# Expert outputs of a mixture of experts added in DRAM instead of being stored per slot and gathered, with six weight buffers instead of four

### Which function is being tuned?

```
x = layernorm(x + attention_and_ffn_stack(x))   # 4 layers, 2048 x 1024 a core
xf = x.reshape(T, D)                            # T = 2048 tokens, D = 1024
shared = silu(xf @ Ws_up) @ Ws_down
aff = xf @ centroids.T                          # E = 64 experts
_, idx = top_k(aff + expert_biases, 8)
w = sigmoid(take_along_axis(aff, idx, axis=1)); w = w / (sum(w) + 1e-8)
cw = zeros(T, E).at[arange(T)[:, None], idx].add(w)
h = silu(einsum('td,edf->etf', xf, W_up))       # F = 512
y = einsum('etf,efd->etd', h, W_down)
routed = einsum('etd,te->td', y, cw)
x = layernorm(x + shared + routed)
```

### What does the change do?

The outputs are no longer stored per slot. Two sums `acc` in DRAM are cleared during layer 0. Each output is multiplied by its slot's gate while it is copied from PSUM; the gate comes with the token's row, whose width in `xn` grows from 2,048 to 2,304 bytes, and VectorE picks it out, one instruction a tile. An indirect DMA of GpSimd then adds the tile to the token rows of sum 0 or 1 (even and odd tiles); an add starts only when the one before it into the same sum has landed. Empty slots add to 128 spare rows, and gathers skip them. At the end 32 plain DMAs read the two sums. Streams and weight buffers go from 4 to 6, and TensorE runs half of the next tile's up before the transposes of the hidden rows and half after.

```diff
-NSTR = 4
-XRING = 8
+NSTR = 6
+XRING = 7
...
-    ys = nc.dram_tensor("ys", [NTILE * 128, D], F32).ap()
+    acc = [nc.dram_tensor("acc%d" % k, [T + 128, D], F32).ap()
+           for k in range(2)]
...
             for j in range(NTILE):
                 if j + 1 < NTILE:
-                    ex_up(j + 1)
+                    ex_up(j + 1, 0, 4)
                 ex_th(j)
+                if j + 1 < NTILE:
+                    ex_up(j + 1, 4, 8)
                 if j + 2 < NTILE:
                     ex_tx(j + 2)
                 ex_down(j)
...
+            def slot_gate(j):
+                s = tile_at(j)
+                dve.wait_ge(d_xi[j % XRING], 16 * (j // XRING + 1))
+                op = dve.scalar_tensor_tensor(
+                    sm(c0 + 64, 64), tile_row[:, 0:64], ex[:, s:s + 1],
+                    xs_cw(j), op0=ALU.is_equal, op1=ALU.mult,
+                    accum_out=gate[:, j:j + 1])
...
-                dve.tensor_copy(yv(j, 512, 1024), fbank(3 + 2 * (j % 2))
-                                ).then_inc(S.s_yD, 1)
+                dve.tensor_scalar(yv(j, 512, 1024), fbank(3 + 2 * (j % 2)),
+                                  gate[:, j:j + 1], None, op0=ALU.mult
+                                  ).then_inc(S.s_yD, 1)
...
+            def scatter(j):
+                gp.wait_ge(S.s_yA, j + 1)
+                gp.wait_ge(S.s_yD, j + 1)
+                if j >= 2:
+                    gp.wait_ge(d_sc[j % 2], 16 * (j // 2))
                 s = tile_at(j)
                 gp.indirect_dma_start(
+                    acc[j % 2], bass.IndirectOffsetOnAxis(
+                        dest[:, s:s + 1].bitcast(U32), 0), yv(j), None,
+                    compute_op=ALU.add).then_inc(d_sc[j % 2], 16)
...
             for j in range(NTILE):
                 if j + XRING < NTILE:
                     gp.wait_ge(S.s_tx, j + 1)
+                    gp.wait_ge(S.s_gate, j + 1)
                     gather(j + XRING)
+                scatter(j)
                 if j + NSTR < NTILE:
                     gp.wait_ge(S.s_y, j + 1)
                     fetch(j + NSTR)
-            for k in range(4):
-                gp.wait_ge(d_y[k], 16 * (NTILE // 4))
             gp.wait_ge(S.s_y, NTILE)
-            for n in range(NT * TOPK):
+            for k in range(2):
+                gp.wait_ge(d_sc[k], 16 * (NTILE // 2))
+            for n in range(2 * NT):
                 if n >= 16:
                     gp.wait_ge(S.s_cb, n - 15)
-                gp.indirect_dma_start(
-                    gv(n), None, ys, bass.IndirectOffsetOnAxis(
-                        slots[:, n:n + 1].bitcast(U32), 0)
-                ).then_inc(d_g[n % 16], 16)
+                t = n // 2
+                gp.dma_start(gv(n), acc[n % 2][t * 128:(t + 1) * 128, :]
+                             ).then_inc(d_g[n % 16], 16)
...
+            for k in range(2):
+                sp.dma_start(
+                    acc[k].rearrange("(t p) n -> p t n", p=128),
+                    zeros.unsqueeze(1).broadcast_to([128, NT + 1, 1024])
+                ).then_inc(S.d_zz, 16)
```

More of the change, by code:

```diff
@@ L29 @@
 NTILE = 192
-NSTR = 4
-XRING = 8
+NSTR = 6
+XRING = 7
+XW = 1152
 ORING = 16
@@ L65 @@
     "s_te", "s_xn", "s_cw", "s_rk", "s_ohp", "s_oht", "s_inv", "s_idx",
-    "d_cv", "d_wb0", "d_wb1", "d_wb2", "d_wb3",
-    "d_y0", "d_y1", "d_y2", "d_y3",
+    "d_cv", "d_cw", "s_gate", "s_zz", "d_zz",
+    "d_wb0", "d_wb1", "d_wb2", "d_wb3", "d_wb4", "d_wb5",
+    "d_sc0", "d_sc1",
     "s_tx", "s_xe", "s_u", "s_hs", "s_th", "s_he", "s_y", "s_yA", "s_yD",
     "s_cb", "s_nm", "s_fsq", "s_fpre", "s_fstd", "s_fmur", "d_o0", "d_o1",
-] + ["d_g%d" % k for k in range(16)] + ["d_xi%d" % k for k in range(8)] + [
+] + ["d_g%d" % k for k in range(16)] + ["d_xi%d" % k for k in range(XRING)] + [
     "d_xz%d" % k for k in range(6)]
@@ L110, in build_program @@
     wexp = nc.dram_tensor("wexp", [NE * 128, 8192], BF16).ap()
-    xn = nc.dram_tensor("xn", [T, D], BF16).ap()
-    ys = nc.dram_tensor("ys", [NTILE * 128, D], F32).ap()
+    xn = nc.dram_tensor("xn", [T, XW // 2], F32).ap()
+    acc = [nc.dram_tensor("acc%d" % k, [T + 128, D], F32).ap()
+           for k in range(2)]
     with ExitStack() as stack:
@@ L128, in build_program @@
         d_w2 = [S["d_w2_%d" % k] for k in range(4)]
-        d_wb = [S.d_wb0, S.d_wb1, S.d_wb2, S.d_wb3]
-        d_y = [S.d_y0, S.d_y1, S.d_y2, S.d_y3]
+        d_wb = [S["d_wb%d" % k] for k in range(NSTR)]
+        d_sc = [S.d_sc0, S.d_sc1]
         d_o = [S.d_o0, S.d_o1]
@@ L213, in build_program @@
         at = wk[:, 19464:20488]
+        zeros = wk[:, 18440:20488].bitcast(F32)
         def nb_v(u):
@@ L234, in lnix @@
             return (2 * i + which) * NT + t
-        wbuf = [slot(3, 0, 8192), slot(1, 0, 8192), slot(2, 0, 8192),
-                slot(0, 0, 8192)]
+        wbuf = [slot(3, 0, 8192), slot(1, 0, 8192), aT[:, 0:8192],
+                slot(2, 0, 8192), slot(0, 0, 8192), wk[:, 0:8192]]
         sig = slot(2, 0, 2048).bitcast(F32)
@@ L243, in build_program @@
         ge = slot(2, 4288, NTILE)[0:64, :]
-        ex = slot(2, 4480, 2 * NTILE).bitcast(F32)
-        same = slot(2, 4864, 2 * NTILE).bitcast(F32)
+        ex = wk[:, 20480:20864].bitcast(F32)
+        gate = wk[:, 20864:21248].bitcast(F32)
+        dest = wk[:, 21248:21632].bitcast(I32)
+        inv0 = smalls[:, 0:NTILE].bitcast(I32)
+        same = wk[:, 13312:13696].bitcast(F32)
         tpos_i = slot(2, 5248, 256).bitcast(I32)
@@ L256, in build_program @@
         k8 = wk[:, 23040:23296].bitcast(F32)
-        w8 = wk[:, 23296:23552].bitcast(F32)
         slots = wk[:, 23552:23808].bitcast(I32)
@@ L284, in oht, with xs_row, xs_cw @@
             return wk[:, o:o + NTILE].bitcast(F16)
+        xs_at = [aT[:, 12288:12288 + XW], aT[:, 12288 + XW:12288 + 2 * XW],
+                 aT[:, 12288 + 2 * XW:12288 + 3 * XW],
+                 wk[:, 16384:16384 + XW], wk[:, 16384 + XW:16384 + 2 * XW],
+                 wk[:, 22016:22016 + XW], wk[:, 22016 + XW:22016 + 2 * XW]]
         def xs_in(j):
-            o = (j % XRING) * 1024
-            return aT[:, o:o + 1024]
+            return xs_at[j % XRING][:, 0:1024]
+        def xs_row(j):
+            return xs_at[j % XRING].bitcast(F32)
+        def xs_cw(j):
+            return xs_at[j % XRING][:, 1024:1152].bitcast(F32)
         def xs_T(j, lo=0, hi=1024):
@@ L762, in ex_tx, with ex_up @@
                 mm.then_inc(S.s_tx, 1)
[L764 to L768, removed]
+            def ex_up(j, lo, hi):
+                if lo == 0:
+                    te.wait_ge(d_wb[j % NSTR], 16 * (j // NSTR + 1))
+                    te.wait_ge(S.s_xe, j + 1)
+                    if j >= 2:
+                        te.wait_ge(S.s_hs, j - 1)
                 wb = wbuf[j % NSTR]
-                for dt in range(8):
+                for dt in range(lo, hi):
                     mm = te.matmul(fbank(j % 2),
@@ L774, in ex_up @@
                                    start=(dt == 0), stop=(dt == 7))
-                mm.then_inc(S.s_u, 1)
+                if hi == 8:
+                    mm.then_inc(S.s_u, 1)
             def ex_th(j):
@@ L804, in tensor_program @@
             ex_tx(1)
-            ex_up(0)
+            ex_up(0, 0, 8)
             for j in range(NTILE):
                 if j + 1 < NTILE:
-                    ex_up(j + 1)
+                    ex_up(j + 1, 0, 4)
                 ex_th(j)
+                if j + 1 < NTILE:
+                    ex_up(j + 1, 4, 8)
                 if j + 2 < NTILE:
@@ L923, in attention @@
             def attention(i):
+                if i == 1:
+                    act.wait_ge(S.d_zz, 32)
                 for n in range(8):
@@ L963, in y_out @@
                 act.wait_ge(S.s_y, j + 1)
+                act.wait_ge(S.s_gate, j + 1)
                 if j >= 4:
-                    act.wait_ge(d_y[j % 4], 16 * (j // 4))
+                    act.wait_ge(d_sc[j % 2], 16 * ((j - 4) // 2 + 1))
                 elif j == 0:
                     act.wait_ge(S.s_idx, 1)
-                act.copy(yv(j, 0, 512),
-                         fbank(2 + 2 * (j % 2))).then_inc(S.s_yA, 1)
+                act.activation(yv(j, 0, 512), fbank(2 + 2 * (j % 2)),
+                               AF.Copy, scale=gate[:, j:j + 1]
+                               ).then_inc(S.s_yA, 1)
             act.wait_ge(S.s_cst, 1)
@@ L1310, in vector_program, with gates @@
                         "p (d n) -> p d n", d=8)).then_inc(S.s_te, 1)
+            def gates():
+                dve.wait_ge(S.s_sg, 2)
+                here(dve.tensor_tensor(CW, mk, sig,
+                                       op=ALU.mult))
+                cw3 = CW.rearrange("p (t n) -> p t n", t=NT)
+                here(dve.reduce_sum(sm(c0 + 128, NT), cw3, axis=AX.X))
+                here(dve.tensor_scalar(sm(c0 + 144, NT), sm(c0 + 128, NT), 1e-8,
+                                       None, op0=ALU.add))
+                here(dve.reciprocal(sm(c0 + 160, NT), sm(c0 + 144, NT)))
```

(100 more changed lines are left out.)

### Where does the old version spend its time?

The page is one execution under the profiler, slowest core; times in us unless marked ns, Lnnn a source line. Parts: engine busy times, 40 slices in busy tenths (PEclk is TensorE's granted clock), DMA queues, the critical chain, the costliest instruction groups (busy, mean ns, idle before and its releaser), DMA issues.

```text
span 5015.1 us, 68906 instructions; the slowest of 8 cores (4974.6 to 5015.1 us)
## 1 busy us (share of the span) xinstructions
PE 4124.6 (82%) x22548; PEld 1950.5 (39%) x22548; DVE 2225.4 (44%) x4199; ACT 1489.0 (30%) x3166; POOL 816.7 (16%) x895
## 2 busy tenths in 40 slices
PE   2998999899999989899989989996777777778700
PEld 1444444344444444444434444442333333334300
DVE  2564333666333556533345643444533333323267
ACT  3444122545311344421144432223111111112111
POOL 0000000000000000000000000002733333333275
PEclk9999999999999999999999999997999999999955
DMA  6666453372745166455317465601387876787798
GB/s 138 83 86 85 68 85 50 51 101 38 115 68 75 27 88 98 66 79 75 51 34 109 61 111 81 119 11 58 118 260 230 269 235 220 243 241 225 234 310 297
DMA packets 271554, 625.94 MB, mean 125 GB/s; under 512 B 35952, under 2 KB 135280, under 8 KB 262896
## 3 DMA queue, kind: packets, MB, share of 16 engines
q0 software_dynamic: 231472, 490.99, 50.3%
q1 hardware_dynamic: 39744, 130.54, 6.8%
HBM read 1011.62 MB, written 247.46 MB: 251 GB/s over the span
## 4 chain that ended last, share of the span: by engine, by line
PE 61%; DMA 13%; DVE 11%; issue 9%; ACT 4%; POOL 1%; DVEq 0%; SPq 0%; ACTq 0%; POOLq 0%
PE Pf L613 18%; PE Pf L640 17%; DMA wS<-wexp,wk 10%; PE Pf L360 5%; PE Pf L795 5%; PE Pf L771 5%; PE Pf L550 4%; PE Pf L368 3%; ACT wk L893 2%; DMA wS<-ys,wk 2%; POOL wS L1640 1%; DVE x_sb L1240 1%; DVE aT L1085 1%; ACT wk L873 1%; DVE smalls L1137 1%
## 5 line engine op out<-in xcount | busy, mean ns | idle before, releaser
L1240 DVE TENSOR_TENSOR x_sb<-Pf,x_sb 128x1024 f32<-128x1024 f32 x512 | 626.3, 1224 | 1090.8 <-PE Pf L640 1002.8
L640 PE MATMUL Pf<-wS,wk 128*128 128x512 bf16 x4224 | 959.3, 385 | 3.7 <-DVE x_sb L1240 3.0
L613 PE MATMUL Pf<-aT,wS 128*128 128x512 bf16 x4224 | 934.2, 384 | 21.7 <-ACT wk L955 16.7
L955 ACT ACTIVATE wk<-Pf,smalls 128x512 bf16<-128x512 f32 x512 | 351.3, 687 | 1311.2 <-PE Pf L613 1311.2
L613 PEld LDWEIGHTS Pf<-aT,wS 128*128 128x128 bf16 x4224 | 414.8, 99 | 528.8 <-issue 42.0
L640 PEld LDWEIGHTS Pf<-wS,wk 128*128 128x128 bf16 x4224 | 405.8, 98 | 507.6 <-issue 129.6
L771 PE MATMUL Pf<-wS,aT 128*128 128x512 bf16 x1536 | 413.1, 418 | 178.3 <-DMA wS<-wexp,wk 173.2
L368 PE MATMUL Pf<-wS,aT 128*128 128x512 bf16 x2048 | 490.5, 384 | 3.3 <-ACT wk L911 1.7
L795 PE MATMUL Pf<-wS,aT 128*128 128x512 bf16 x1536 | 366.1, 381 | 97.0 <-DVE aT L1442 82.7
L1524 POOL DMA_INDIRECT wS<-wexp,wk x192 | 190.0, 989 | 765.4 <-PE Pf L795 698.9
L771 PEld LDWEIGHTS Pf<-wS,aT 128*128 128x128 bf16 x1536 | 155.7, 104 | 401.7 <-issue 256.4
(11 more groups left out here) (192 smaller groups left out, 4337.5 us busy)
## 6 DMA issues: line engine op xcount, KB each, us to landing
ys<-wk SPq DMA_DIRECT2D x192, 512.0 KB
wexp<-Wup POOLq DMA_DIRECT2D x64, 1024.0 KB, 13.3
wexp<-Wdn POOLq DMA_DIRECT2D x64, 1024.0 KB, 18.1
wS<-W POOLq DMA_DIRECT2D x64, 1024.0 KB, 14.7
x_sb<-x SPq DMA_DIRECT2D x4, 2048.0 KB, 42.8
wS<-Wk POOLq DMA_DIRECT2D x4, 2048.0 KB, 14.3
wS<-Wq POOLq DMA_DIRECT2D x4, 2048.0 KB, 14.6
wS<-Wv POOLq DMA_DIRECT2D x4, 2048.0 KB, 14.0
```

Source lines behind the costliest of these rows:

```text
L613: mm = te.matmul(fbank(bank), slot(k, dt * 512 + fs * 128, 128), aTv(dt, tc * 512, (tc + 1) * 512), start=(dt == 0), stop=(dt == 7))
L640: mm = te.matmul(fbank(pair + half), hidv(fs, t * 128, (t + 1) * 128), slot(k, 4096 + fs * 1024 + half * 512, 512), start=(fs == 0), stop= ...
L955: op = act.activation(dst, fbank(j % 2), AF.Gelu, bias=sm(BH + g * 4 + fs), scale=1.0)
L1240: op = dve.tensor_tensor(xt(t), fpair(pair), xt(t), op=ALU.add)
```

### What were the times without the change?

| what | value |
|---|---|
| median of 3 runs | 5025.77 us |
| profiled execution, its span | 5016.09 us, 5015.1 us |
| experts, 192 tiles | 3590 to 4765 us |
| gathering and adding the slots, last norm, output | 4765 to 5015 us |
| TensorE, VectorE, ScalarE, GpSimd busy over the span | 82%, 44%, 30%, 16% |
| DMA by software queue (GpSimd's) | 490.99 MB |
| DMA by hardware queue (SyncE's) | 130.54 MB |

### What was expected?

The prediction took DMA to bound both the experts' stage and the tail: 5,026 - 155 (tail) + 35 (experts) = about 4,905 us. It forecast 4,890 us, 8 times in 10 between 4,680 and 5,130 us.

### What happened to the run time?

The edit saved 2.4% of the run time.

The changed kernel takes 4,901.89 and 4,904.55 us where the kernel before takes 5,020.98 to 5,025.77 us: a ratio of 0.9759, 95% interval 0.9731 to 0.9788. Two further runs of the changed kernel (5,444.00 and 5,400.51 us), in which one die of the chip had a lower clock, and one of the kernel before that was as much longer (5,399.20 us) are left out.

What follows compares the result with a forecast made beforehand.

Steps and rivals of the forecast that it cites:

- The steps: Whole kernel: 5,026 us before, less 155 us in the tail, plus 35 us in the experts' stage, about 4,905 us.
- The tail: Work after the last expert tile: bound by DMA before, 250 us, to fall by 155 us to 95 us.
- 78 us for the bytes: In the tail: 25 MB of sums and output at 323 GB/s, with VectorE's 32 additions fitting under them.
- The stage: Experts' stage: DMA replaces the weight wait as bound; about 1,210 us, 35 us more than before.
- The add: Experts' stage: each add assumed to cost twice the plain store, 2.64 us of DMA a tile against 1.32 us.
- Weights and gathers: Experts' stage: the software queue's DMA time for weights and gathers, 3.33 us a tile, as in the kernel before.
- The engines' work: Experts' stage: DMA needs 6.0 us a tile, 1,150 us, before some 25 us given back.
- skipped gathers: Experts' stage: leaving out the gathers of empty tiles gives back some 25 us of DMA time.
- the longer lead of six buffers: Experts' stage: more time for each weight fetch should allow the DMA engines to be 0.93 busy.
- 4.7 us a tile: Experts' stage: what TensorE alone would allow with six buffers and the split up, 900 us in all.
- The way to a slower kernel: Experts' stage: add at three times the store, or add waits emptying the queue; stage 1,480, kernel 5,175 us; slower 0.22.
- The way to a faster one: Experts' stage: an add costs hardly more than a store; stage 1,000 us, kernel 4,695 us.

### Why was the prediction right?

The main cause of the gain is the tail, and of its small size the adds. The work after the last tile fell from 250 to 100 us, because 16.8 MB of sums are read back where 67 MB of slots were gathered; the experts' stage grew from 1,175 to 1,211 us, because an add takes an estimated 3.0 to 3.5 us of the DMA engines where the store before took 1.3 us, and the engines are now busy 0.97 of the stage in place of 0.77. With the adds turned into plain indirect stores, and nothing else changed, the stage took 993 us in the median of the cores in place of 1,187.

The steps added up to 4,905 us, 4,890 us was forecast, and 4,901.89 and 4,904.55 us were measured. That close a hit is partly luck, in the tail and in the stage. Point by point:

- The tail was put at 95 us, 155 us less than before, by the bytes that remain at the rate the gathers had. It took 100 us, 150 us less. The gain is right: the gathers had kept DMA 0.99 busy, and their bytes are gone. But DMA is not the bound of what is left, 0.80 busy in the last 100 us. Once the first sum has come back, the 16 token tiles go through the last norm at 4.67 us each, with ScalarE and VectorE waiting for each other, 75 us in all, of which an estimated 5 us are waits for output buffers (75 less 15 steps of 4.67). The prediction had 78 us for the bytes, let VectorE's additions fit under them and gave the norm no time; that the two come out alike is luck. This is read from the trace and not from a run that changes the tail.
- The stage was put at 1,210 us, with DMA as the bound in place of the wait for weights. It took 1,211 us on the slowest core. Right in mechanism: when every add was done twice, the stage grew by 584 us, 3.04 us an add, so the engines had no room.
- Its size owes something to terms that were off and cancel. The add was taken as twice the store, 2.64 us; the doubled adds give 3.04 us by the stage's growth, 2.3 times the 1.32 us of the store, and 3.46 us by the queue's share. The 2.0 us that went when the adds became stores give 3.3 us, if an indirect store costs the 1.32 us of the plain one, which no run prices by itself. Weights and gathers were carried over at 3.33 us a tile; 6.04 us less the add leaves an estimated 2.6 to 3.0 us. The Trainium skill (DMA: Bandwidth & Descriptors, Rules for kernel authors) says that an accumulating DMA reads its destination and writes it later. That an add takes more of the engines than a store agrees, at 3.04 against 1.32 us; the read itself shows in no byte count here.
- The engines' work was put at about 1,125 us (1,150 less 25 for skipped gathers) and their busy share at 0.93, through the longer lead of six buffers. It was 1,172 us, 47 us more, at 0.97: the two differences cancel, and 1,210 came out as 1,211. That the buffers are needed is shown: with the adds kept and four streams and buffers again, the engines were busy 0.88 and the kernel took 5,012.41 us, hardly less than before. Without the buffers the adds would have eaten nearly the whole gain of the tail.
- The prediction let TensorE come down to 4.7 us a tile, 900 us, if nothing held it. In the changed kernel this never shows: it still idles 1.6 us a tile before up and down, 1.4 us before. With stores in place of adds one core comes near it, with no idle time before down at all; its stage took 980 us, 5.1 us a tile, at a granted clock of 0.84, so part of the time at 1.2 in place of 2.4 GHz, where the changed kernel had 0.93. What the split up is worth alone was not measured.
- The way to a slower kernel was an add of three times the store, or an empty queue through the wait of each add for the one before the last. The second part exists and is small: with four sums in place of two the kernel took 4,865.88 and 4,876.44 us, 32 us less, and the engines went from 0.97 to 0.995 busy. The 248.6 us that GpSimd waited for adds were mostly the backlog of a full queue: with four sums that wait went, and GpSimd waited 248.4 us for the next output in its place.
- The way to a faster one was an add that costs hardly more than a store, with a stage of 1,000 us. The size fits: with plain indirect stores the stage took 993 us. The add is what did not come so cheap.

### What carries over to other kernels?

In this kernel an accumulating DMA moved the same payload at more than twice the price of a store (an estimated 3.0 to 3.5 against 1.3 us for 512 KB): count it as such in the DMA time of the stage that it goes into, not only the bytes that it saves later. It paid here because the stage had 0.23 of its DMA time free and the tail had little else to do; the deeper weight buffers were what made that free time usable. When a transfer shrinks, price what lay under it: here the last norm, 75 us, took the tail over. When an engine waits long for its own transfers, look first at whether the queue is full: if it is, taking the wait away gives little.

### What did the runs show of the hardware that was not expected?

The add is dearer for GpSimd too: one indirect add is an instruction of 1.61 us, the same DMA without the add one of 1.01 us. The second shape below is the run with stores, on core 2.

```profile
L1601 POOL DMA_INDIRECT acc<-wk x159 | 256.6, 1614 | 336.5 <-DMA acc<-wk 268.2 <-DVE wk L1507 25.5 <-issue 25.1
```

```profile
L1601 POOL DMA_INDIRECT acc<-wk x145 | 146.1, 1008 | 221.9 <-DMA acc<-wk 150.3 <-DVE wk L1507 35.7 <-issue 19.0
```

The read of an add shows in no byte count of the profile. The kernel with adds and the one with stores read and wrote as much, and adding every tile twice raised only the bytes written (against four sums, by 100.66 MB, the 192 added tiles of 512 KB):

```profile
HBM read 967.58 MB, written 265.81 MB: 252 GB/s over the span
```

```profile
HBM read 967.58 MB, written 265.81 MB: 256 GB/s over the span
```

So GB/s tells little of how full the engines are: adds moved 225 GB/s at a DMA share of 0.97, stores on core 2 272 GB/s at 0.80.

With stores the cores no longer agree: 964 us on one, 1,133 us on another, where adds kept them within 27 us. On core 7, the longest, VectorE and ScalarE waited for a source that the trace does not name (here from 3,700 to 4,450 us):

```profile
L1478 DVE COPY aT<-Pb 128x1024 bf16<-128x1024 bf16 x126 | 87.1, 691 | 241.9 <-remote 161.7 <-PE Pb L781 56.8 <-issue 19.8
...
L998 ACT ACTIVATE wk<-Pf,wk 128x512 f32<-128x512 f32 x125 | 85.9, 687 | 278.2 <-PE Pf L819 158.9 <-remote 91.7 <-DMA acc<-wk 20.1
```

By the program these can be the landing of a store four tiles back, which frees the output buffer, or of a gather, both behind weights in one queue. This was not tried, and why cores 5 to 7 alone show it stays open. The changed kernel has such waits too (102.1 us of line 1478 between 3,700 and 4,650 us); what they cost there was not measured, but its engines are busy 0.97 of the stage.

A queue's share can pass 1: 102.6% of the 16 engines' time with two adds a tile. The share counts the time that packets took, so a value near 1 says that the engines are full, and small differences close to it say little.
